# Carried products moved ahead of the projections on TensorE, and the odd taps of a block convolution summed in a shared PSUM bank

## What was changed

`carried` of a chunk leaves the end of its step and is issued in the next one, between `exponents` and the projections. The projections no longer wait for `carried_part` before they start: the B half (into `pb[0]`) waits for `sums` alone, the C half (into `pb[1]`) for `carried_part`. On VectorE `sums` goes ahead of `rest_of_s`. The odd taps of the block convolution are summed in `misc_bank` rather than in SBUF; so ScalarE's first odd tap waits until `rest_of_s` has read that bank, and `lin` waits for tap 7 and is issued after `chunk_states`.

```diff
-        chain = [bank[6][:], wk([P, T])]
+        chain = [bank[6][:], misc_bank[:]]
...
                     for j in range(2):
+                        if j == 1:
+                            act.wait_ge(sl_done, t.at(4).count())
                         act.activation(chain[j]..., block_source(u, j), ACT.Copy, scale=dww[:, j:j + 1]).then_inc(begun, 1)
...
+                if g:
+                    sums(g)
                 if t:
                     rest_of_s(t)
-                if g:
-                    sums(g)
...
                     pe.wait_ge(o1_done, t.at(3).count())
+                    pe.wait_ge(dw_chain, t.at(4).count(8, 6))
                     mm(misc_bank[:], lin1[:], x1[u.slot][:], start=True, stop=True).then_inc(lin_done, 1)
...
                 pe.wait_ge(t2_done, g.back(1).count(2))
-                pe.wait_ge(t1_done, g.back(1).count())
                 passes = ((0, 0), (0, 1), (1, 0))
                 for k in range(2):
+                    if k == 1:
+                        pe.wait_ge(t1_done, g.back(1).count())
...
                 if g:
                     exponents(g)
+                if z:
+                    carried(z)
+                if g:
                     inputs(g)
...
                     pointwise(t, 1)
-                    lin(t)
                 if tail:
                     past(g, 2, 4)
                 if g:
                     chunk_states(g)
+                if t:
+                    lin(t)
...
-                if g:
-                    carried(g)
```

## The computation

```python
# layer 0: five shifted copies of x, three depthwise convolutions (1x1, 3x3 dilation 8, 3x3 dilation 12), a 1x1, a shortcut
s = nnstacking(x)
x = conv1x1(dw(s, w1) + dw8(s, w2) + dw12(s, w3), w4) + x
# layer 1
o = silu(depthwise3x3(lin1(x)) + dw_b)            # the "block convolution"
s = o.reshape(b, c, h * w) @ fc_in                # 32 numbers for each of 16384 positions
y1 = mamba2(s); y2 = flip(mamba2(flip(s)))        # two directions; state of 64 x 64
o = batchnorm(((y1 + y2) @ fc_out).T)
x = sigmoid(conv4 @ o) * x + x
# mamba2: z, x, B, C, dt are projections of s; x, B, C pass a causal convolution of 4 taps and a silu;
# h = exp(dt * A) * h + dt * x * B;   y = h . C + D * x;   y = rmsnorm(y * silu(z)) @ W_out
```

## Baseline

| what | value |
|---|---|
| time, median of 3 runs (lowest, highest) | 6770.54 us (6763.34, 6772.06) |
| the profiled execution: its own time, its span | 6756.68 us, 6754.9 us |
| busy share: TensorE, VectorE, ScalarE, GpSimd | 85%, 68%, 53%, 35% |
| chain of work that ended last: TensorE, VectorE, DMA, ScalarE | 49%, 12%, 8%, 2% |
| block convolution on VectorE (L1033), a tap summed in PSUM | 1024 of them, mean 745 ns |
| the same, a tap summed in SBUF | 768 of them, mean 1007 ns |
| `rest_of_s` on VectorE (L1044) in the step shown below | 0.43 us |

### Its profile

One profiled execution on the slowest core, in us unless ns is written; L12 is line 12 of the kernel. 1 busy time (PEld: TensorE's weight loads), 2 busy tenths in 40 slices (PEclk: granted clock), 3 DMA queues, 4 the chain that ended last, 5 costly groups with the idle time before them and its releaser, 6 DMA issues.

```text
span 6754.9 us, 242918 instructions
## 1 busy us (share of the span) xinstructions
PE 5743.2 (85%) x89252; PEld 3197.6 (47%) x89252; DVE 4610.0 (68%) x8970; ACT 3576.7 (53%) x5626; POOL 2390.1 (35%) x3353
## 2 busy tenths in 40 slices
PE   8999999967599879969969978996996996998666
PEld 3444444433255445535535545554553554555222
DVE  4555555535588868868868877886886887666433
ACT  4555555523366556646646655664664664443455
POOL 0000000000066545636636545654563663554000
PEclk9999999988799999989989989998998998999888
DMA  7999999967566556646646645664664664555999
GB/s 282 333 335 333 336 333 335 334 224 171 121 175 174 154 140 176 175 119 177 176 117 177 174 137 156 173 170 121 177 177 117 177 175 141 172 171 157 372 427 413
DMA packets 851837, 1435.81 MB, mean 213 GB/s; under 512 B 106384, under 2 KB 550640, under 8 KB 792944
## 3 DMA queue, kind: packets, MB, share of 16 engines
q1 hardware_dynamic: 851440, 1430.90, 66.1%
HBM read 865.37 MB, written 565.19 MB: 212 GB/s over the span
## 4 chain that ended last, share of the span: by engine, by line
PE 49%; DVE 12%; DMA 8%; issue 6%; ACT 2%; SPq 1%; POOL 1%; DVEq 0%; ACTq 0%; POOLq 0%
PE bank L1360 6%; PE bank L1369 5%; DVE arena L1116 4%; PE bank L1316 4%; DMA result<-arena 4%; PE bank L1313 3%; PE bank L1320 3%; PE bank L1314 3%; PE bank L1329 3%; PE bank L1318 3%; DMA arena<-in_x 2%; PE bank L1408 2%; PE bank L1385 2%; PE bank L1420 2%; DMA arena<-y_spill 2%
## 5 line engine op out<-in xcount | busy, mean ns | idle before, releaser
L1262 PE MATMUL bank<-arena 32*128 32x512 f16 x15360 | 880.4, 375 | 19.6 <-DVE arena L966 10.6
L1033 DVE SCALAR_TENSOR_TENSOR bank<-arena,dww,bank 128x512 f32<-128x512 f32 x1024 | 763.0, 745 | 35.1 <-ACT bank L798 35.1
L1033 DVE SCALAR_TENSOR_TENSOR arena<-arena,dww 128x512 f32<-128x512 f32 x768 | 773.3, 1007 | 0.0
L806 ACT ACTIVATE arena<-arena,dwb 128x512 f32<-128x512 f32 x256 | 184.8, 722 | 1103.7 <-DVE arena L1038 1103.7
L974 DVE TENSOR_SCALAR arena<-bank 128x512 f32<-128x512 f32 x512 | 329.7, 686 | 643.1 <-PE bank L1262 643.1
L698 POOL TENSOR_TENSOR arena<-arena 128x512 f32<-128x512 f32 x256 | 325.4, 1271 | 1090.7 <-DVE arena L1128 1090.7
L1116 DVE SCALAR_TENSOR_TENSOR arena<-arena,bank 128x64 f32<-128x64 f32 x2048 | 574.5, 281 | 188.5 <-PE bank L1408 123.7
L706 POOL TENSOR_TENSOR rs<-ssq,minus_half 128x8 f32<-128x8 f32 x256 | 518.9, 2027 | 471.7 <-DVE ssq L1142 471.7
L1262 PEld LDWEIGHTS bank<-arena 32*128 32x128 f16 x15360 | 370.9, 91 | 516.7 <-issue 108.2
L758 ACT ACTIVATE arena<-bank 128x512 f32<-128x512 f32 x512 | 276.5, 591 | 526.1 <-PE bank L1262 526.1
L658 POOL MEMSET arena<- 128x780 f32 x2 | 1.5, 749 | 1403.8 <-SPq L511 1403.8
(11 more groups left out here) (226 smaller groups left out, 12376.7 us busy)
## 6 DMA issues: line engine op xcount, KB each, us to landing
stack_spill<-arena SPq DMA_DIRECT2D x256, 1024.0 KB, 4.0
arena<-stack_spill SPq DMA_DIRECT2D x257, 512.0 KB
arena<-s_spill SPq DMA_DIRECT2D x1024, 128.0 KB, 3.4
arena<-stack_spill SPq DMA_DIRECT2D x514, 192.0 KB
arena<-y_spill SPq DMA_DIRECT2D x72, 1024.0 KB, 9.7
arena<-center_spill SPq DMA_DIRECT2D x257, 256.0 KB
arena<-in_x SPq DMA_DIRECT2D x257, 256.0 KB
arena<-in_x_planes SPq DMA_DIRECT2D x128, 512.0 KB, 5.2
```

The costliest lines, as they stand in the source:

```text
L1033: dve.scalar_tensor_tensor(rows(acc_odd) if j == 7 else sum_j, block_source(u, j), dww[:, j:j + 1], sum_j, ALU.mult, ALU.add).then_inc(dw_ ...
L1262: ins = mm(bank[r][:], tw[g, j * TG:j * TG + 4 * MB], xx[g, bs, XB + COFF[j]:XB + COFF[j] + W], start=n == 0, stop=n == len(work) - 1)
```

## Timing with the edit

Faster: a run takes 2.3% less time than it did.

| what | before | after |
|---|---|---|
| time, median (lowest, highest) | 6769.7 us (6763.34, 6772.06) | 6613.82 us (6607.66, 6615.61) |
| profiled execution: its span | 6754.9 us | 6612.7 us |
| ratio after / before, 95% interval | | 0.977 [0.9753, 0.9786] |
| mean step with tile and chunk, steps 7 to 28 of each map | 15.53 us | 14.95 us |

The kernel is faster by 156 us; forecast were 52. The step means are differences between the starts of `scaled_x` on VectorE. Between the two profiled executions, the seven maps that run both pipelines give 136.1 us (3894.7 to 3758.6), the last map's chunks alone 19.5 (472.5 to 453.0), and the rest of the program takes 13.4 us more. The profiled execution of the kernel before took 6756.68 us, 13 us less than its timed median, so these 13.4 us are not shown to come from the change.

The account below looks back on a forecast made before the run. The prediction took a new ring through ScalarE and VectorE as the bound: 15.27 us against 15.43, 36 us over 224 steps, plus 16 us from the last map, about 52 us in all, giving 6718 us, range 6640 to 6770.

Parts of the forecast that it names:

- TensorE sets the step, barely: TensorE, before the change: idles 0.61 us ahead of carried products, 0.28 ahead of projections; own work about 14.5 us a step.
- the cheaper odd taps: Block convolution on VectorE: fall from 1007 towards 745 ns, freeing up to 0.8 us a step; VectorE only waits longer.
- the ring: ScalarE and VectorE: first odd tap, squares, norm, states, `sums`, `rest_of_s`, then the next first odd tap; 15.27 us.
- the ring's sum: ScalarE and VectorE: 5.71, 5.67, 2.50, 0.86, 0.43 and about 0.1 us make 15.27 against 15.43, 0.16 a step.
- the baseline: Old step with tile and chunk: 15.43 us, read between two first odd taps on ScalarE, for all 224 steps.
- the last map: Its 32 steps, without a tile and so no ring: may give 0.5 us each, 16 us in all.

## Afterwards

### Why the forecast had the right mechanism and the wrong size

**The main cause.** The kernel went from 6769.7 to 6613.82 us because the carried products run behind the exponents and only the C half of the projections (into `pb[1]`) waits until VectorE has taken them, which fills most of TensorE's idle time at the end of a step with its own work. In the mean of steps 7 to 28 of each map, the time from `fc`'s end to the projections' start fell from 2.52 to 1.75 us; the rest of the step grew from 13.01 to 13.20, as the C half waits. With the order edits alone (these two, and `sums` ahead of `rest_of_s`), and the block convolution as it was, the kernel took 6588.06 us (ratio 0.9736): more than the whole gain. The two edits need each other: without the move of the carried products the ratio was 0.9869, without the separate wait 0.9971. The place of `sums` alone showed no clear effect (0.9754 with `rest_of_s` first).

**Right: TensorE sets the step, barely, and the change takes its idle time away.** The prediction counted 0.61 us of idle time ahead of the carried products and 0.28 us ahead of the projections, and so 14.5 us of TensorE's own work in a step. After, a step shows 0.26 and none. With the order alone a step takes 14.80 us in the mean, of which TensorE waits about 0.4: 0.17 show as idle time, and 0.26 hide between the two halves of the projections, whose matmuls start 0.45 us apart there and 0.19 in the kernel before. That leaves about 14.4 us of own work, so the term held. The hidden part shows in the starts of the matmuls and in the idle time of the weight load, not in that of the matmuls.

**Right: the cheaper odd taps buy nothing beside the new order.** They did fall, from a mean of 1007 ns to 748 (in a group with the even taps), and VectorE's wait for the squares grew from 0.72 to 1.87 us in a step. With the order in place, `sums` ahead of `rest_of_s`, the bank costs 26 us (6588.06 to 6613.82). With `rest_of_s` first no cost shows: the ratio is 0.9754 without the bank and 0.9731 with it.

**Right in mechanism: the ring.** The prediction said that the first odd tap, waiting for `rest_of_s`, closes a ring: tap, tables and silus on ScalarE, squares, norm, mixes, states, `sums`, `rest_of_s`. The trace after shows this chain, and taking `sums` out of it (with `rest_of_s` put first) gained 28 us, to 6586.21. So it is the bank's wait together with the new place of `sums` that holds the kernel at 6613.82.

**Wrong: the ring's sum.** This is the step that failed. The prediction took the new step to be as long as the ring and added the ring up to 15.27 us, only 0.16 below the old step. Measured are 14.85 in one step and 14.95 on average; VectorE's terms were too long:

| term of the ring | forecast | after |
|---|---|---|
| first odd tap to the squares' end (ScalarE) | 5.71 | 5.70 |
| handover to the norm | 0 | 0.03 |
| norm to the states (VectorE) | 5.67 | 5.49 |
| states | 2.50 | 2.40 |
| `sums` | 0.86 | 0.78 |
| `rest_of_s`, with handovers | 0.53 | 0.45 |
| sum | 15.27 | 14.85 |

ScalarE's part came out to 0.01 us. Some 0.25 of the 0.42 us come from overlap: where VectorE's instructions follow each other without a wait, the next one starts 0.07 to 0.1 us before the record of the last one ends. The prediction took the states, `sums` and `rest_of_s` by the lengths of their records, and the stretch from the norm to the states up to the end of its last record. Five taps in a row take 3.38 us, 0.68 each, where the mean record of one is 748 ns. The spacing of starts was in the trace before as well (`sums` to `carried_part` 0.79 us for a record of 0.86), and would have brought the sum to about 15.0. The Trainium skill, Perfetto Trace Analysis, section "DVE / Act Engine Instruction", says that a VectorE record runs to the acknowledgement of the last write, while the next instruction may already fetch once the ALUs are done; the 3.38 us agree. Of the rest, 0.10 us are a pause ahead of `scaled_x` that was shorter after the change (0.18 to 0.08), and 0.05 are handovers, put at 0.1 and measured at 0.03 ahead of the norm and 0.03 behind `rest_of_s`.

**Wrong by less: the baseline.** One step of 15.43 us stood for all; the steps in the middle of a map alternate between about 15.45 and 15.65, and their mean was 15.53. The baseline was thus 0.10 us too low, and the ring, at a mean of 14.95, 0.32 too high: 0.16 + 0.10 + 0.32 makes the measured 0.58 us a step, and 0.58 over 224 steps is 130 of the 156 us.

**Right: the last map.** Its steps without a tile were to give 0.5 us each, 16 us in all; they went from 15.31 to 14.57 us in the median, and the time from its first chunk to its last from 472.5 to 453.0 us.

**Not settled.** The bank alone, on the old order, gained 35 us (6733.82, ratio 0.995). About 16 of them are a step that is 0.11 us shorter in the middle of a map (0.06 from the projections' start to `fc`'s end, 0.05 from there to the next projections); what gives the rest, at the ends of the maps, is open. The part in which the first map runs without chunks took 412.4 us before and 419.0 after in the profiled executions, but this does not show a cost of the bank: three experiments on one chip took 419.5 without the bank and 423.5 and 427.5 with it, and three on another, all without it, 407.0 to 411.9, and the kernel before itself takes 13 us more on the first of these chips than on the second (6768.62 against 6755.71).

### What to carry to other kernels

Where a step ends in a chain over several engines back to TensorE, issue work that TensorE has ready ahead of the one that waits, and let each part of the next work wait only for the buffer that it writes; either half alone may give little. When summing a ring on one engine, take the distances between starts from the trace and not the durations of the records, and take the step as a mean over many. A buffer that is moved into a shared bank to speed up an engine with idle time brings the waits of that bank; put the instruction that frees the bank ahead of others on its engine, which here won back the loss of 26 us.

### What the runs showed of the hardware

Two of the odd taps were slow only beside GpSimd. In the kernel before, taps 3 and 5 took 1.09 us or more in 406 of 512 cases, each beside one of four GpSimd instructions (L698, L701, L680, L681), and at most 0.75 us in the 95 cases with no GpSimd instruction beside them. In the run with the order alone, the timeline shows:

```profile
5445.32 1.32 DVE L1033 SCALAR_TENSOR_TENSOR arena<-arena,dww 128x512 f32<-128x512 f32 x1
...
5446.17 1.60 POOL L701 TENSOR_TENSOR arena<-arena 128x512 f32<-128x512 f32 x1
...
5447.22 1.09 DVE L1033 SCALAR_TENSOR_TENSOR arena<-arena,dww 128x512 f32<-128x512 f32 x1
...
5447.72 0.66 POOL L680 COPY arena<-arena 128x16 f32<-128x16 f32 x1
```

and after the whole change, with these taps read from PSUM:

```profile
5452.04 1.27 POOL L701 TENSOR_TENSOR arena<-arena 128x512 f32<-128x512 f32 x1
...
5453.25 0.20 POOL L680 COPY arena<-arena 128x16 f32<-128x16 f32 x1
```

With both inputs of a tap in SBUF, taps 3 and 5 took 1.32 and 1.09 us beside GpSimd's work, and tap 7, beside a GpSimd instruction on 128x8 elements only, 0.74; the GpSimd instructions took 1.60 and 0.66 us. With one input in PSUM every tap takes 0.74 to 0.76 us, and the same GpSimd instructions 1.27 and 0.20. The Trainium skill, SBUF — State Buffer, section "SBUF: two separate sides", says that VectorE with two SBUF inputs and GpSimd exclude each other on a shared pair of ports, for a whole instruction; the longer times on both engines agree that the two hold each other up, and no run here shows the length of a lock.
